# Nine gathered taps in two groups a chunk instead of three

## What was changed

The nine taps of a chunk go in two groups, taps 0 to 4 and 5 to 8, in place of three of 4, 4 and 1; the last chunk keeps its five groups. The samples of five taps, turned, are 640 columns and lie over two banks of PSUM, so the banks are dealt anew. ScalarE scales the last tap of each group of several from chunk 0 on, not from chunk 2. Since the convolution's matmuls are spread by the number of groups, they now go in three steps and not four.

```diff
--- before.py
+++ after.py
@@ -80,7 +80,7 @@
 PIECES = ((0, 3), (3, 6), (6, ROWS)) + tuple((ROWS * u, ROWS * (u + 1)) for u in range(1, OWN))
 PIECE_OF_SET = (1, 3) + tuple(3 + u for u in range(1, OWN))
 
-GROUPS = ((0, 4), (4, 8), (8, KK))
+GROUPS = ((0, 5), (5, KK))
 LAST_GROUPS = ((0, 2), (2, 4), (4, 6), (6, 8), (8, KK))
 TAP_GROUPS = [(n, i, k0, k1) for n in range(CHUNKS)
               for i, (k0, k1) in enumerate(GROUPS if n < CHUNKS - 1 else LAST_GROUPS)]
@@ -193,8 +193,8 @@
         F_BANK, ET_BANK, SIDE_BANK, Y_BANK = (0, 2), (4, 5), 6, 7
         TAB_BANK = ((0, 1), (2, 3))
         OM_BANK, OMT_BANK = (5, 6, 7, 5, 6), (4, 1, 2, 3)
-        COL_BANK, LAST_COL_BANK = (0, 4, 7), (0, 4, 7, 5, 6)
-        OUT_BANK, LAST_OUT_BANK = (5, 6, 1), 2
+        COL_BANK, LAST_COL_BANK = (0, 4), (0, 4, 7, 5, 6)
+        OUT_BANK, LAST_OUT_BANK = (5, 6, 2), 3
 
         w0_loaded = sem("w0_loaded")
         w1_loaded = sem("w1_loaded")
@@ -328,8 +328,8 @@
 
         def shared_taps(j):
 
-            n, _, k0, k1 = TAP_GROUPS[j]
-            return 1 if n >= 2 and k1 - k0 > 1 else 0
+            k0, k1 = TAP_GROUPS[j][2:4]
+            return 1 if k1 - k0 > 1 else 0
 
         def scaled_of(j):
 
@@ -338,6 +338,12 @@
         def col_bank(n, i):
 
             return (COL_BANK if n < CHUNKS - 1 else LAST_COL_BANK)[i]
+
+        def turned_taps(j):
+
+            n, i, k0, k1 = TAP_GROUPS[j]
+            bank = col_bank(n, i)
+            return ps[:, bank:bank + -(-(k1 - k0) // 4)].rearrange("p b n -> p (b n)")[:, 0:(k1 - k0) * CH]
 
         def with_twin(weights):
 
@@ -634,10 +640,10 @@
                 pe.wait_ge(samp_done, j + 1)
                 if n == CHUNKS - 1 and col_bank(n, i) in OUT_BANK:
                     pe.wait_ge(out_ready, OUT_BANK.index(col_bank(n, i)) + 1)
-                elif n:
+                elif n and col_bank(n, i) in COL_BANK:
                     pe.wait_ge(cols_ready, group_at(n - 1, COL_BANK.index(col_bank(n, i))) + 1)
                 for k in range(k0, k1):
-                    tr = pe.transpose(ps[:, col_bank(n, i), (k - k0) * CH:(k - k0 + 1) * CH],
+                    tr = pe.transpose(turned_taps(j)[:, (k - k0) * CH:(k - k0 + 1) * CH],
                                       samp[:, n % NCH, k, :], ident)
                 tr.then_inc(cols_done, 1)
 
@@ -852,7 +858,7 @@
                     act.wait_ge(out_done, u - 1)
                 act.wait_ge(cols_done, j + 1)
                 act.activation(cols[:, u % 2, k0:k1, c * CH:(c + 1) * CH],
-                               ps[:, col_bank(n, i), 0:(k1 - k0) * CH].rearrange("p (k n) -> p k n", n=CH),
+                               turned_taps(j).rearrange("p (k n) -> p k n", n=CH),
                                ACT.Copy).then_inc(cols_ready, 1)
 
             def finish(i):
```

## The program it belongs to

```python
om = _conv3x3(x, w_off, b_off)
mask = jax.nn.sigmoid(om[:, 2 * KK:])
...
cols = _bilinear_gather(x, py, px) * mask[:, None]     # four corners, weighted and added
out = jnp.einsum('bckhw,ock->bohw', cols, w.reshape(O, C, KK))
out = out + b[None, :, None, None]
out = out * inv[None, :, None, None] + (beta - running_mean * inv)[None, :, None, None]
return jax.nn.relu(out)
```

## Where the time went without the edit

| | |
|---|---|
| median of 3 runs | 347.8 us (347.73 to 348.72) |
| the profiled execution, its time | 346.83 us |
| its span, slowest core (6) | 345.0 us |
| spans of the eight cores | 339.3 to 345.0 us |
| first gather's issue starts | 211.51 us |
| last gather's issue starts, ends | 334.75 us, 336.11 us |
| 81 gathers' issues (L1243), mean of one | 1237 ns |
| busy: DVE, PE, ACT, POOL | 79%, 75%, 55%, 53% |

### One profiled run, no edit

One profiled execution on the slowest core, in us unless ns is written; L12 is line 12 of the kernel. 1 busy time (PEld: TensorE's weight loads), 2 busy tenths in 40 slices (PEclk: granted clock), 3 DMA queues, 4 the chain that ended last, 5 costly groups with the idle time before them and its releaser, 6 DMA issues.

```text
span 345.0 us, 4916 instructions; the slowest of 8 cores (339.3 to 345.0 us)
## 1 busy us (share of the span) xinstructions
PE 260.4 (75%) x1521; PEld 212.6 (62%) x1521; DVE 271.9 (79%) x580; ACT 188.6 (55%) x473; POOL 182.0 (53%) x183
## 2 busy tenths in 40 slices
PE   2969999999999999999999998951212741318465
PEld 1557988999898998889998875341111321104344
DVE  0679999899998999999998567779995665746864
ACT  1458799877898768868887552020222242222353
POOL 4353257432475322334343023787878787778770
PEclk9999999999999999999999999975555785556988
DMA  7384010000100001000000054656555556555561
GB/s 191 120 245 157 2 36 0 0 3 2 36 0 2 0 3 35 2 0 2 1 3 0 2 198 149 179 152 191 159 167 166 174 156 200 164 172 167 167 211 55
DMA packets 10193, 31.64 MB, mean 92 GB/s; under 512 B 1735, under 2 KB 2680, under 8 KB 10168
## 3 DMA queue, kind: packets, MB, share of 16 engines
q0 software_dynamic: 6480, 21.24, 21.0%
q1 hardware_dynamic: 3688, 10.10, 9.7%
HBM read 27.02 MB, written 3.13 MB: 87 GB/s over the span
## 4 chain that ended last, share of the span: by engine, by line
PE 45%; POOL 25%; DVE 10%; issue 10%; ACT 5%; DMA 4%; POOLq 0%; SPq 0%; DVEq 0%; ACTq 0%
POOL patch L1243 25%; PE ps L532 15%; PE ps L473 9%; PE ps L465 9%; DVE e_lo L980 2%; PE ps L402 2%; DMA x_own<-in_x 2%; PE ps L415 2%; PE ps L590 2%; DVE nmax L962 2%; PE ps L417 1%; PE ps L416 1%; ACT e_sb L760 1%; PE ps L445 1%; DMA patch<-patch_table,idx 1%
## 5 line engine op out<-in xcount | busy, mean ns | idle before, releaser
L1243 POOL DMA_INDIRECT patch<-patch_table,idx x81 | 100.2, 1237 | 33.6 <-issue 24.4
L1198 POOL TENSOR_SCALAR a_sb<-e_sb,rden 128x640 f32<-128x640 f32 x72 | 57.7, 802 | 93.4 <-DVE rden L970 93.3
L772 ACT ACTIVATE e_hi<-ps 128x256 fp32r<-128x256 f32 (+1 forms) x144 | 60.3, 437 | 24.9 <-PE ps L473 21.4
L980 DVE TENSOR_TENSOR e_lo<-ps,e_hi 128x256 fp32r<-128x256 f32 (+1 forms) x144 | 65.7, 481 | 6.4 <-ACT e_hi L772 4.5
L640 PE MATMUL ps<-w,samp 128*128 128x128 f32 x81 | 21.7, 393 | 61.5 <-DVE samp L1165 60.4
L473 PE MATMUL ps<-w,a_sb 128*128 128x128 f32 x360 | 67.3, 273 | 0.5 <-DVE e_lo L980 0.4
L1152 DVE TENSOR_TENSOR patch<-patch,wts 128x512 f32<-128x512 f32 (+2 forms) x29 | 39.2, 1352 | 26.4 <-DMA patch<-patch_table,idx 26.2
L640 PEld LDWEIGHTS ps<-w,samp 128*128 128x128 f32 x81 | 13.1, 193 | 71.0 <-DVE samp L1165 67.5
L760 ACT ACTIVATE e_sb<-ps,nmax 128x576 f32<-128x576 f32 x72 | 53.1, 738 | 5.7 <-DVE nmax L962 5.5
L843 ACT ACTIVATE patch<-patch,wts 128x128 f32<-128x128 f32 x64 | 20.4, 390 | 65.4 <-DMA patch<-patch_table,idx 65.4
L465 PE MATMUL ps<-phi,theta 128*128 128x288 f32 x288 | 52.9, 306 | 3.3 <-DMA phi<-phi 2.2
(11 more groups left out here) (101 smaller groups left out, 372.6 us busy)
## 6 DMA issues: line engine op xcount, KB each, us to landing
x_rest<-in_x SPq DMA_DIRECT2D x6, 576.0 KB, 8.5
patch<-patch_table,idx POOLq DMA_INDIRECT x81, 3.7
phi<-phi SPq DMA_DIRECT2D x4, 288.0 KB, 3.0
patch_table<-stage SPq DMA_DIRECT2D x3, 384.0 KB, 2.5
patch_table<-stage SPq DMA_DIRECT2D x2, 512.0 KB, 2.7
x_own<-in_x SPq DMA_DIRECT2D x1, 576.0 KB, 7.5
wd<-in_w_conv SPq DMA_DIRECT2D x1, 576.0 KB, 9.7
x_own<-in_x SPq DMA_DIRECT2D x1, 384.0 KB, 6.0
```

The lines of the kernel that those rows point to most:

```text
L772: act.activation(e_hi[:, u % 2, k0:k1, span], ps[:, turned_bank(n, part), 0:(k1 - k0) * CH].rearrange("p (k n) -> p k n", n=CH), ACT.Copy) ...
L980: dve.tensor_tensor(e_lo[:, u % 2, k0:k1, span], ps[:, turned_bank(n, part), 0:(k1 - k0) * CH].rearrange("p (k n) -> p k n", n=CH), e_hi[: ...
L1198: pool.tensor_scalar(a_sb[:, n % 4, :].rearrange("p (h m) -> p h m", h=2), with_twin(e_sb[:, n % 4, :]), rden[:, n % 4:n % 4 + 1], 0.0, AL ...
L1243: pool.indirect_dma_start(patch[:, n % NCH, k].rearrange("p j o -> p (j o)"), None, patches, bass.IndirectOffsetOnAxis(ap=idx[:, n * KK + ...
```

## Forecast, written ahead of the run

The prediction took GpSimd's 81 gathers, issued one behind another, to bound the second half. Longer products cost 3.6 us, less 1.0 us in chunks 0 and 1, so 2.6 us more: 350.3 us, range 346.2 to 353.5.

## Measured

The kernel now needs 4.0% more time.

| | before | after |
|---|---|---|
| median of all runs | 348.08 us (4 runs) | 363.17 us (4 runs) |
| ratio of after to before | | 1.040, 95% interval 1.034 to 1.046 |
| profiled execution, its time | 346.83 us | 362.40 us |
| its span, slowest core | 345.0 us (core 6) | 360.6 us (core 5) |
| GpSimd's gathers of that core, first start to last end | 211.51 to 336.11 us | 211.61 to 350.65 us |

What follows compares the result with a forecast made beforehand.

Steps and rivals of the forecast that it cites:

- slower, as said: Whole kernel: chances were slower 0.57, within 0.20, faster by over 0.3% 0.23.
- The step that failed: Chunk 0: ScalarE scales a tap behind its offset copies; VectorE's first sums start some 5 us later, not reaching GpSimd.
- The second half of the step: First chunks: GpSimd's buffers are three chunks deep, so the later first sums of VectorE should not reach it.
- The step on the longer products: Chunks 2 to 7: four-tap product, 2280 for 1761 ns, and longer sum delay GpSimd's issues; 0.6 us a chunk, 3.6 us.
- 1.0 us for the first two: Chunks 0 and 1: one four-tap product becomes a three-tap one, 0.5 us less each, giving back up to 1 us.
- 0.52 and 0.3 less 0.2 us: Each of chunks 2 to 7: 0.52 us longer product wait, some 0.3 us longer sum, about 0.2 us given back.
- The rival of the prediction: Five-tap product lands just behind an issue's start; waits shrink 0.4 us a chunk, 345.5 us; faster by over 0.3%: 0.23.

## Review

### Why the prediction was wrong

The forecast was 350.3 us; it was slower, as said, but by 4.0% and not by 0.7%.

**The step that failed.** It is the one that priced ScalarE's early scaling at nothing. The prediction saw that ScalarE's scaling in chunk 0 stands behind its copies of the offsets and put VectorE's first sum "some 5 us later", which "should not reach" GpSimd, because the patch buffers are three chunks deep. That 5 us took for granted that TensorE's signal arrives when its matmul ends. On six cores of the changed kernel it was at most 3.7 us late: the first sum started between 225.1 and 231.6 us, and the cost was absorbed as forecast, with no wait of GpSimd for indices or buffers. On cores 5 and 7 the signal came 25.4 and 22.2 us behind the matmul, and the first sum started at 252.3 and 250.0 us. The second half of the step failed with it. What ended GpSimd's supply was not only the buffers: the indices of chunk 3 are made behind the first groups, so GpSimd can get no further than 27 gathers ahead. On core 5 it stood 17.80 us, waiting for them.

**Main cause of the outcome: a ring of waits through ScalarE's early scaling.** VectorE's first sum waits for the scaled tap, the scaling stands behind the copy of the last offsets, and the copy waits for a TensorE signal that is held on some cores while gathers run. Meanwhile nothing but GpSimd moves, until it has issued all 27 gathers it has indices for and stands too, 17.80 us on the slowest core. With the scaling alone added to the old kernel the time was 361.21 us against 347.72 us (ratio 1.043); with the groups alone it was 351.96 us (1.011). With everything in place but the copy of the last offsets moved behind the first group's scaling it was 353.25 us (1.017), and with GpSimd made to stop behind 9 gathers until the copy was made it was 353.31 us (1.014 against 348.37 us), with no late signal on any core of its trace. The signal is late without the ring too, but by 3.0 us at most in the traces of the old kernel and of the groups alone; with the early scaling behind the copy and the gathers running on, it was 12.2 to 26.9 us on one or two cores of each trace. Why it is longer there is not shown.

**The trace before showed a hint that was missed.** The prediction read the slowest core alone, core 6, where the signal is prompt. On core 5 of the kernel before:

```profile
223.67 0.25 PE L613 MATMUL ps<-halo,wo 128*27 128x48 f32 x2
...
223.88 2.75 POOL L1243 DMA_INDIRECT patch<-patch_table,idx  x1 [0.27 <-issue]
225.92 0.57 ACT L824 ACTIVATE om_sb<-ps,w 27x384 f32<-27x384 f32 x1 [7.22 <-remote]
```

The copy starts 2.0 us behind the matmul's end, and 2.2 us on core 7, the same two cores. There it cost nothing, since no sum waited for ScalarE. It also came at a time when a long product on VectorE held up GpSimd's issue (2.75 us). In the changed kernel VectorE has nothing to run during the wait, so no product slows the gathers: on core 5 they go out every 1.2 us from 223.91 us on without a gap. That such a product lets the signal through is not shown, and one trace speaks against it: with the copy moved behind the scaling, an issue on core 1 was held to 2.03 us by a product from 225.88 us on, and the signal of the matmul that had ended at 224.78 us still came at 232.09 us. The runs show only that stopping the gathers does it.

**The step on the longer products held in mechanism.** It said that an issue meeting a four-tap product waits half a microsecond longer, and the next some 0.3 us for the longer sum. Measured on core 1: an issue of 2.80 us beside a product of 2.29 us, and the next 1.36 us. Before, core 6 had 2.23 us beside 1.76 us and then 1.05 us, and core 1 itself 2.37 us and then 1.09 us. The sum was 2.6 us, 3.6 us for chunks 2 to 7 less 1.0 us for the first two (its own steps, 0.52 and 0.3 less 0.2 us over six chunks, give 3.7 us, and 347.8 plus 2.6 us is 350.4 us). Cores 0 to 3, with no late signal, grew by 3.2 us in the mean of one execution. The groups alone cost 3.9 us (1.1% of 347.7 us); they leave out the early scaling and with it the 1.0 us, so they are to be held against 3.6 us and more. No run measures the 2.6 us by itself. The nearest is the one that made GpSimd stop behind 9 gathers: it was 4.9 us over the old kernel's 348.37 us, and the stop itself took 2.2 to 2.9 us of GpSimd's time, which leaves 2.0 to 2.7 us (an estimate from these numbers, with an interval on the ratio of 0.9% to each side). So the size isn't contradicted. The Trainium skill, page "SBUF — State Buffer", section "SBUF: two separate sides", says that VectorE and GpSimd share one pair of ports as an exclusive lock, held for the whole of an instruction by whichever starts first; a VectorE instruction with two inputs in SBUF takes it only against a GpSimd operation that reads SBUF. The trace agrees in that the product had started 0.30 us ahead of the issue, ran its usual 2.29 us, and the issue ended 0.81 us behind the product's end, at 279.12 us.

**The rival of the prediction** was that landings move so that the products miss the issues, for 345.5 us. It did not happen: on core 1 the products of five-tap groups still start 0.3 us ahead of an issue (276.02 and 276.32 us). A slower side with the 15 us was not among the cases, so the range was too narrow for what was in the diff: a new dependence of the critical start on an engine that itself waits.

**What stays open** is what holds the signal. The wait that was seen is ScalarE's, for a matmul whose record had ended, and the semaphore's own record shows it rise only 0.03 us ahead of the copy. The Trainium skill, page "Perfetto Trace Analysis", section "Per-engine timelines", says that the end shown for a TensorE instruction is estimated from its size, and that the semaphore is raised only when PSUM has acknowledged the bytes. So the record's 225.14 us doesn't prove that the matmul was then complete. No run here was built to tell a matmul held in its last step from a signal held on its way. One trace points to the way. With the scaling alone added to the old kernel, core 2 shows VectorE waiting for its own signals while gathers go out every 1.25 us:

```profile
263.00 0.18 DVE L1124 TENSOR_SCALAR rest<-frac 128x54 f32<-128x54 f32 x1
...
265.00 0.21 DVE L1125 SCALAR_TENSOR_TENSOR inside<-frac,inside 128x54 f32<-128x54 f32 x1 [1.81 <-remote]
```

The second waits only for the first and for what VectorE did before it; the same pair a set earlier had 0.04 us between them. So neither TensorE nor PSUM is needed for a late signal, if one of 2 us is the same thing as one of 25 us, which is not shown. What is shown is that it isn't TensorE's idleness: with 5.4 us of added matmuls straight behind it, which started at once, the signal was 26.9 us late. And it isn't a fixed time: with GpSimd made to wait for the copy behind its 18th gather it was 13.0 us.

### What to carry to other kernels

When work moves to another engine, look at what stands ahead of it in that engine's order, not at its busy time: here ScalarE was nearly half idle, and 1.3 us of scaling put a wait of 25 us in front of VectorE's first sum. If the moved work must go there, put it ahead of whatever waits for a third engine; that change of order alone took the loss from 4.0% to 1.7%. Look too at every other wait for that engine on the way to the bottleneck: with the order changed, a second late signal, of the turned offsets, still cost GpSimd 6.57 us on one core. Read such a wait on every core, not only on the slowest: the same two cores already showed it, at 2 us, while it still cost nothing.

### What the runs showed of the hardware

- A semaphore of TensorE reached ScalarE 22 to 27 us behind the record's end on some cores, and 0.04 us behind it on others, in the same program and the same execution. It happened while GpSimd issued gathers every 1.2 us, and not on any core when the gathers had stopped ahead of the matmul (0.04 us on all eight).
- It is not one matmul's: with the copy moved behind the scaling, the signal of the turned offsets came at least 11.4 us late on core 1, and with the scaling alone at least 9.2 us late on core 0. In the latter run VectorE's signals to itself came up to 2.2 us late on core 2.
- Which cores have it is not fixed: 5 and 7 in the profile of the changed kernel, 1 and 3 in the later runs (26.2 us on core 1 and 12.2 us on core 3 with the scaling alone). In each profile with a late signal the longest of these delays was on an odd core. There an undisturbed issue follows the last one by 0.27 us of gap, on even cores by 0.30 us (core 4 of the changed kernel); whether that matters was not tried.
- The view of waits calls such a wait "remote". No core writes to another here; it was the core's own semaphore, which rose 0.03 us ahead of the instruction that waited, long behind the end of the one that raises it.
